# Two cross-attention layers, an MLP and a latent attention: norms by row tiles, early context keys, high halves on ScalarE, rounded maxima

**Profile.** How to read it: one execution, slowest core, us unless ns; L and a number is a source line. 1 busy time by engine, 2 the same in 40 slices (tenths; PEclk the granted TensorE clock), 3 DMA queues, 4 the chain that set the end, 5 groups by cost and what they waited for, 6 DMA issues and landing times.

```text
span 168.6 us, 3013 instructions; the slowest of 8 cores (164.1 to 168.6 us)
## 1 busy us (share of the span) xinstructions
PE 151.0 (90%) x1122; PEld 115.8 (69%) x1122; DVE 103.4 (61%) x211; ACT 84.2 (50%) x155; POOL 74.2 (44%) x97
## 2 busy tenths in 40 slices
PE   6697886999999996999977989969998999989993
PEld 2354564587788865779867469949986675746992
DVE  0542483328984569899686555557888875315841
ACT  3034234333635161654749169944888668363520
POOL 4305666887848983620460790033998000010000
PEclk9999999999999999999997599999999999999999
DMA  4799999999999749999200000000000000000001
GB/s 78 253 313 334 322 294 338 335 331 327 320 296 270 264 111 313 258 336 299 84 0 0 0 0 0 4 0 0 0 0 2 4 0 4 2 0 0 4 0 62
DMA packets 6642, 23.43 MB, mean 139 GB/s; under 512 B 739, under 2 KB 1763, under 8 KB 5988
## 3 DMA queue, kind: packets, MB, share of 16 engines
q1 hardware_dynamic: 6628, 23.24, 43.8%
HBM read 22.98 MB, written 0.26 MB: 138 GB/s over the span
## 4 chain that ended last, share of the span: by engine, by line
PE 46%; issue 17%; POOL 17%; DVE 6%; DMA 6%; ACT 4%; SPq 2%; POOLq 1%; DVEq 0%
PE ps L457 39%; DMA rowc<-in_bo 6%; POOL w_lo L357 5%; POOL rowc L383 5%; POOL bvw L374 3%; PE ps L569 2%; DVE hT_lo L1142 1%; SPq L299 1%; ACT Kst L989 1%; PE ps L525 1%; PE ps L487 1%; ACT gT L984 1%; PE ps L522 1%; DVE pn L1108 1%; DVE pT_lo L1085 1%
## 5 line engine op out<-in xcount | busy, mean ns | idle before, releaser
L383 POOL TENSOR_TENSOR rowc<-rowc,bvw 128x256 f32<-128x256 f32 x32 | 24.5, 767 | 2.3
L374 POOL TENSOR_TENSOR bvw<-ring,consts 128x1024 f32<-128x1024 f32 x8 | 15.2, 1901 | 7.1 <-DMA ring<-in_wo 6.0
L457 PE MATMUL ps<-ring,ctxT 128*64 128x256 f32 x128 | 15.7, 383 | 1.4 <-DMA ring<-in_wk 1.4
L357 POOL TENSOR_TENSOR w_lo<-ring,w_hi 128x2048 fp32r<-128x2048 f32 x3 | 13.7, 4577 | 5.9 <-ACT w_hi L945 5.7
L349 POOL TENSOR_TENSOR rstd<-vareps,mhalf 128x2 f32<-128x2 f32 x4 | 2.8, 708 | 30.6 <-DVE vareps L1283 20.4
L1255 DVE TENSOR_REDUCE mx<-ps 128x2 f32<-128x640 f32 x16 | 13.0, 823 | 1.8 <-PE ps L457 1.3
L457 PE MATMUL ps<-warm 128*128 128x512 bf16 x42 | 12.9, 456 | 1.3 <-POOL warm L336 1.3
L457 PEld LDWEIGHTS ps<-ring,ctxT 128*64 128x64 f32 x128 | 9.1, 136 | 6.5 <-issue 2.0
L457 PE MATMUL ps<-VW_hi,pT_hi 128*128 128x256 f32 x32 | 10.1, 316 | 1.4 <-DVE pT_lo L1085 1.4
L906 ACT ACTIVATE fold_raw<-ps 128x514 f32<-128x514 f32 x8 | 4.8, 597 | 12.5 <-PE ps L457 12.5
L1026 ACT ACTIVATE plat<-ps 128x512 f32<-128x512 f32 x16 | 8.7, 595 | 4.5 <-PE ps L457 4.5
(11 more groups left out here) (177 smaller groups left out, 421.9 us busy)
## 6 DMA issues: line engine op xcount, KB each, us to landing
ring<-in_wq SPq DMA_DIRECT2D x8, 514.0 KB, 20.0
ring<-in_wk SPq DMA_DIRECT2D x8, 512.0 KB, 19.9
ring<-in_wv SPq DMA_DIRECT2D x8, 512.0 KB, 19.6
ring<-in_wo SPq DMA_DIRECT2D x8, 512.0 KB, 19.1
ring<-in_wmlp SPq DMA_DIRECT2D x4, 1024.0 KB, 12.1
l1w<-in_l1w SPq DMA_DIRECT2D x1, 1024.0 KB, 12.6
rows_bc<-in_rows SPq DMA_DIRECT2D x4, 128.0 KB, 11.8
x_sb<-in_x SPq DMA_DIRECT2D x1, 256.0 KB, 3.8
```

The source lines that it names most:

```text
L357: nc.gpsimd.tensor_tensor(w_lo[n][:, W_HALF[half]], w_full[n][:, W_HALF[half]], w_hi[n][:, W_HALF[half]].bitcast(F32), ALU.subtract).then_ ...
L374: nc.gpsimd.tensor_tensor(bvw[:], wring(g, "o").rearrange("p (h d) -> p h d", d=D), const("biasv", g * GH, (g + 1) * GH).unsqueeze(2).broa ...
L383: nc.gpsimd.tensor_tensor(rowc[:, g // NG], rowc[:, g // NG], bvw[:, h], ALU.add).then_inc(sem("rowc_done"), 1)
L457: return pe.matmul(o, w, r, start=start, stop=stop, **k)
```

**Timings so far.**

- Time, median of 3 runs: 169.55 us (168.25 to 170.23)
- Time of the profiled execution: 170.41 us
- Its span (first to last instruction, slowest core): 168.6 us
- Spans of cores 0 to 7: 165.8, 168.5, 164.1, 168.5, 166.8, 168.6, 167.6, 165.1 us
- Mean granted TensorE clock of cores 0 to 7: 0.990, 0.980, 1.000, 0.980, 0.990, 0.980, 0.990, 1.000
- TensorE matmul busy: 151.0 us (90%)
- VectorE busy: 103.4 us (61%)
- ScalarE busy: 84.2 us (50%)
- GpSimd busy: 74.2 us (44%)
- DMA: 23.43 MB

**Task.**

```python
def cross_attention(q_in, kv_in):      # H = 16, K = 128
    kh = concat(kv_in @ wk + bk, bias_k); vh = concat(kv_in @ wv + bv, bias_v)
    w = softmax((q_in @ wq + bq) @ kh.T / sqrt(K))
    return (w @ vh) @ wo + bo
x = x + cross_attention(layer_norm(x), ctx)                  # layer 0
x = x + cross_attention(layer_norm(x), ctx)                  # layer 1
lat = x + gelu(layer_norm(x) @ w_fc1 + b_fc1) @ w_fc2 + b_fc2
q = lat @ q_w + q_b                                          # latent block
k, v = split(concat(ctx, lat) @ kv_w + kv_b)                 # 64 + 256 keys
a = softmax(where(mask, q @ k.T / 16, -inf)) @ v
o = rms_norm(a @ out_w + out_b + lat) * postnorm_w
out = gelu(o @ mlp_w1 + mlp_b1) @ mlp_w2 + mlp_b2 + lat
```

**Modification.**

- Third norm: the last group's second row tile is summed in a bank of its own, to which ScalarE and TensorE first move the running sum (`sum_1`). Statistics and root are made for one row tile at a time. The last norm's root is split by row tile too.
- The context's key projection of the latent block moves ahead of the last weighted sum, its value projection stays behind.
- ScalarE writes the high halves of the turned norm straight from PSUM, and then the full rows; VectorE makes only the low halves.
- GpSimd makes the low half of the first MLP weights in four pieces, the last of them behind the softmax of group 7; two adds wait for the second norm.
- ScalarE: two pieces of rounded MLP weights move behind `pt_hi(7)`, and the tables of gelu and exp are loaded at other places.
- The first product of the MLP starts with four hidden chunks in place of two, in another order; warm products are 16, 6, 6 and 7, 4 in place of 14, 3, 5 and 8, 5.
- At the start the first logits stand behind the second group's projections, and x is added to the sum later.
- The latent maxima are written rounded and turned by a product with a rounded identity in place of a float32 transpose.

```diff
-WARM_BANK = (KV, FREE)
+WARM_BANK = (LOG + 1, FREE)
+SUM_1 = KV
...
-AHEAD, EARLY = 4, 2
+AHEAD, EARLY = 4, 4
...
-WARM_UP, WARM_FIRST = 14, (2, 3)
-WARM_NORM, WARM_TURN = (5, 8), 5
+WARM_UP, WARM_FIRST = 16, (2, 6)
+WARM_NORM, WARM_TURN = (6, 7), 4
...
+        mx1 = sb("mx1", [P, ROWS + QT * PAIRS_1 * (P - ROWS)], F32R)
...
-                pool.wait_ge(sem("vareps_done"), n + 1)
-                nc.gpsimd.tensor_tensor(rstd[:], vareps[:], mhalf[:].unsqueeze(1).broadcast_to([P, QT, 1]), ALU.pow
-                                        ).then_inc(sem("rstd_done"), 1)
+                tiles = (slice(0, QT),) if n < LAYERS else (slice(0, 1), slice(1, QT))
+                for tile in tiles:
+                    count = tile.stop - tile.start
+                    pool.wait_ge(sem("vareps_done"), QT * n + tile.stop)
+                    nc.gpsimd.tensor_tensor(rstd[:, tile], vareps[:, tile], mhalf[:].unsqueeze(1).broadcast_to([P, count, 1]),
+                                            ALU.pow).then_inc(sem("rstd_done"), count)
...
+            def low_first(part):
+
+                pool.wait_ge(sem("w_hi_done"), part // 2 + 1)
+                at = slice(part * FC * D // 4, (part + 1) * FC * D // 4)
+                nc.gpsimd.tensor_tensor(w_lo[0][:, at], w_full[0][:, at], w_hi[0][:, at].bitcast(F32), ALU.subtract
+                                        ).then_inc(sem("w_lo_done0"), 1)
...
             root(1)
-            split_bias(5); adds(6); products(7); split_bias(6); adds(7); split_bias(7)
-            low_weights(0, (0,))
+            split_bias(5)
+            pool.wait_ge(sem("hTl_done"), DC * LAYERS)
+            adds(6); split_bias(6); products(7); adds(7); split_bias(7)
+            low_first(0); low_first(1); low_first(2)
+            pool.wait_ge(sem("pn_done"), G)
+            low_first(3)
             root(2)
...
+            nc.gpsimd.tensor_copy(ident_r[:], ident[:]).then_inc(sem("ident_r_done"), 1)
...
@@ -578,11 +596,20 @@
                     pe.wait_ge(sem("z_done"), 2 * QT)
                 for qt in range(QT):
                     rows = slice(qt * P, (qt + 1) * P)
+                    o = ps[:, SUM_1, 0:D] if (g, qt) == (G - 1, 1) else ps[:, AV, qt * D:(qt + 1) * D]
                     for j in range(PAIRS):
                         for n, (p, w) in enumerate(((pT_hi, VW_hi), (pT_lo, VW_hi), (pT_hi, VW_lo))):
-                            ins = mm(ps[:, AV, qt * D:(qt + 1) * D], p[:, g % 2, j, rows], w[:, g % NG, j, :],
+                            ins = mm(o, p[:, g % 2, j, rows], w[:, g % NG, j, :],
                                      False, g % NG == NG - 1 and (j, n) == (PAIRS - 1, 2), skip_group_check=True)
+                    if (g, qt) == (G - 1, 0):
+                        ins.then_inc(sem("sum_0_mm"), 1)
                 ins.then_inc(sem("av_mm"), 1)
...
+            def move_sum_1():
+
+                pe.wait_ge(sem("sum_1_done"), 1)
+                pe.wait_ge(sem("ptl_done"), G - 1)
+                mm(ps[:, SUM_1, 0:D], ident[:], sum_1[:], True, False, skip_group_check=True)
...
-            X()
             keep_warm(WARM_FIRST[1], FOLD + 1)
             pe.wait_ge(sem("const_in"), 16)
-            Bk(0); A(0, "v"); Tw(0); turn_first_values(); C(0); E(0)
-            A(1); Tkv(1); Bk(1); C(1)
+            Bk(0); A(0, "v"); Tw(0); turn_first_values(); C(0)
+            A(1); E(0); Tkv(1); X(); Bk(1); C(1)
...
-            Ft(6); Gv(5); Gv(6); Ft(7); Gv(7)
+            Ft(6); Gv(5); Gv(6); Ft(7); move_sum_1()
...
+            def context_keys():
+
+                pe.wait_ge(sem("l1w_in"), 16)
+                pe.wait_ge(sem("vwl_done"), G)
+                for m in range(DC):
+                    for c in range(DC):
+                        mm(ps[:, CB, m * T:(m + 1) * T], kw[:, c, m * P:(m + 1) * P], ctxT[:, c, :], c == 0, c == DC - 1)
+
+            def context_values():
+
+                for e in range(2):
+                    for c in range(DC):
+                        ins = mm(ps[e * T:(e + 1) * T, CB, DC * T:DC * T + D], ctxT[:, c, :], vw[:, c, :], c == 0, c == DC - 1)
+                ins.then_inc(sem("vc_mm"), 1)
...
-                        pe.wait_ge(sem(f"w_lo_done{n}"), 1)
+                        pe.wait_ge(sem(f"w_lo_done{n}"), 1 if n else 4)
...
-                            pe.wait_ge(sem("kvraw_done"), G)
+                            pe.wait_ge(sem("xb_done"), 1)
...
-                for m in range(DC):
-                    for passes in (FC1_PASSES[:2], FC1_PASSES[2:]):
-                        for f in range(EARLY):
-                            fc1(f, m, passes)
+                for f in range(EARLY):
+                    fc1(f, 0, FC1_PASSES[:2])
+                for pair in (range(EARLY // 2), range(EARLY // 2, EARLY)):
+                    for f in pair:
+                        fc1(f, 1, FC1_PASSES[:2])
+                    for f in pair:
+                        for m in range(DC):
+                            fc1(f, m, FC1_PASSES[2:])
...
-            context()
+            context_keys(); Gv(7); context_values()
             mlp(0)
...
                 pe.wait_ge(sem("mx_done"), QT * (i + 1))
+                if i == 0:
+                    pe.wait_ge(sem("ident_r_done"), 1)
                 for qt in range(QT):
                     n = QT * i + qt
-                    ins = pe.transpose(ps[:, TURN_MAX[qt], N1:N1 + P], mx1[:, n * (P - ROWS):n * (P - ROWS) + P], ident[:])
+                    ins = mm(ps[:, TURN_MAX[qt], N1:N1 + P], mx1[:, n * (P - ROWS):n * (P - ROWS) + P], ident_r[:])
                 ins.then_inc(sem("mxt_mm"), 1)
...
@@ -935,10 +970,11 @@
             def turned_norm(n):
                 act.wait_ge(sem("h_mm"), n + 1)
                 first = CONSTS["norm"][0] + n * 2 * DC
-                for m in range(DC):
-                    ins = A_(hT[:, m, :], ps[:, TURN, m * Q:(m + 1) * Q], ACT.Identity,
-                             scale=consts[:, first + m:first + m + 1], bias=consts[:, first + DC + m:first + DC + m + 1])
-                    ins.then_inc(sem("hT_done"), 1)
+                for dst, made in ((hT_hi, "hTh_done"), (hT, "hT_done")):
+                    for m in range(DC):
+                        A_(dst[:, m, :], ps[:, TURN, m * Q:(m + 1) * Q], ACT.Identity,
+                           scale=consts[:, first + m:first + m + 1], bias=consts[:, first + DC + m:first + DC + m + 1]
+                           ).then_inc(sem(made), 1)
...
             kv_out(7); bias_out(6); wk_hi(6); pt_hi(4); vw_hi(6); exp(5); fold_out(7); bias_out(7); wk_hi(7); exp(6)
-            pt_hi(5); w_high(0, 0); w_high(0, 1); vw_hi(7); pt_hi(6); exp(7); w_high(0, 2); pt_hi(7); w_high(0, 3)
+            pt_hi(5); w_high(0, 0); w_high(0, 1); vw_hi(7); pt_hi(6); exp(7)
+            A_(warm_act[:], ones[:, 0:1], ACT.Gelu)
+            act.wait_ge(sem("av_mm"), G - 1)
+            A_(sum_1[:], ps[:, AV, D:2 * D], ACT.Copy).then_inc(sem("sum_1_done"), 1)
+            pt_hi(7); w_high(0, 2); w_high(0, 3)
...
+            A_(warm_act[:], ones[:, 0:1], ACT.Exp)
             act.wait_ge(sem("lat_t_mm"), 1)
             A_(latT[:, 0, :], ps[:, LATB[0], 0:Q], ACT.Copy).then_inc(sem("latT_done"), 1)
...
             q_stacked(0); k_stacked(0, 1)
-            A_(warm_act[:], ones[:, 0:1], ACT.Exp)
...
             x_sum = ps[:, AV, :].rearrange("p (t d) -> p t d", t=QT)
-            norm_source = (x_sb[:], x_sum, x_sum)
+            norm_source = ((x_sb[:, 0], x_sb[:, 1]), (x_sum[:, 0], x_sum[:, 1]), (x_sum[:, 0], ps[:, SUM_1, 0:D]),
+                           (ps[:, YB[0], 0:D], ps[:, YB[1], 0:D]))
...
-            def norm_rows(n):
-                dve.wait_ge(sem("rstd_done"), n + 1)
-                wait(dve, "h_mm", n)
-                for qt in range(QT):
+                V.tensor_scalar(vareps[:], meanvar[:, :, 1:2], LN_EPS, None, ALU.add).then_inc(sem("vareps_done"), QT)
...
+            def tile_stats(n, qt):
+
+                dve.wait_ge(*((sem("av_mm"), G) if qt else (sem("sum_0_mm"), 1)))
+                V.bn_stats(stats[:, qt, :], norm_source[n][qt]).then_inc(sem("stats_done"), 1)
+                dve.wait_ge(sem("stats_done"), QT * n + qt + 1)
+                V.bn_aggr(meanvar[:, qt, :], stats[:, qt, :]).then_inc(sem("var_done"), 1)
+                dve.wait_ge(sem("var_done"), QT * n + qt + 1)
+                V.tensor_scalar(vareps[:, qt], meanvar[:, qt, 1:2], LN_EPS, None, ALU.add).then_inc(sem("vareps_done"), 1)
...
+            def norm_rows(n, tiles=range(QT)):
+                for qt in tiles:
+                    dve.wait_ge(sem("rstd_done"), QT * n + qt + 1 if n >= LAYERS else QT * (n + 1))
+                    wait(dve, "h_mm", n)
                     if n < NORMS - 1:
-                        ins = V.tensor_scalar(z_sb[:, qt, :], norm_source[n][:, qt, :], meanvar[:, qt, 0:1], rstd[:, qt, :],
+                        ins = V.tensor_scalar(z_sb[:, qt, :], norm_source[n][qt], meanvar[:, qt, 0:1], rstd[:, qt, :],
```

(90 more changed lines are left out.)

**After the run.** Run time went down by 3.4%.

The changed kernel takes 163.29 us (median of 4 runs, 162.85 to 165.60) beside 169.89 us of the kernel before on the same chip. The medians lie 6.6 us, or 3.9%, apart; the ratio, worked out without the executions in which some cores ran slower at a lower clock (that of 165.60 us here), is 0.966 with a 95% interval of 0.955 to 0.977. The profiled execution took 163.62 us, its longest span is 161.8 us (core 7).

The account below looks back on a forecast made before the run. The prediction took a serial hand-over from first attention to MLP, not the amount of work, as the bound there. 3.6 us from an earlier first gelu plus 0.9 us of small terms made 4.5 of 169.55: 165.0 us, range 162.6 to 167.8.

Parts of the forecast that it names:

- That the change acts mainly at the hand-over from attention to MLP: Where the first attention ends and its MLP begins: a serial hand-over binds; what it gains, the MLP keeps; 3.6 us.
- GpSimd's later work: At the first gelu: later low weights, with ScalarE's copies, could hold it at 100; with a moved dip, 169.8 us or more.
- The hand-over, 3.6 us to the first gelu: End of first attention: keys fill TensorE's wait, norm and values run together, first gelu at about 97.6 instead of 101.17.
- The clock: In the hand-over: granted clock falls to 0.7 and 0.5, stretching its products; after the change the sum ends at full clock.
- ScalarE busy with weight pieces until 94.6: In the hand-over: about six weight pieces at 0.97 us each after 88.7; turning ends near 94.0, ScalarE free about 94.6.
- ScalarE's high halves and the norm by row tiles: In the hand-over: norm runs beside values; ScalarE writes high halves, then full rows; low halves follow at about 97.1.
- Small terms, 0.9 us: Exponential's table load behind the MLP, shorter turns of the maxima, last norm's high halves: 0.9 us together, an estimate.

**Why the prediction was right in its direction and range, and where its sum was wrong.**

The prediction of 165.0 us, 4.5 us faster, held in direction and range; measured were 163.29 us and 6.6 us. The main cause of the outcome is one that it did not have: GpSimd's work was moved out of the way of VectorE's instructions with two SBUF inputs. With GpSimd's new program alone, added to the kernel before, the time fell from 169.7 to 165.79 us, a ratio of 0.977; 4.0 us, with the fall of the clock gone as well. With GpSimd's old program put back into the changed kernel the ratio was 0.983 in place of 0.966, about 3 us. That the time still lay in the range from 162.6 to 167.8 is owed to the width of the range, as the sum lacked this cause.

**That the change acts mainly at the hand-over from attention to MLP.** On the slowest core this held: of 6.8 us between core 5 before and core 7 after, 4.6 us lie there. On the mean core it did not: 2.9 us of 6.5. What failed is that the sum had nothing for the stretch ahead of it, between the second norm and the last softmax weights, which gave 1.9 us on the mean core and 1.8 on the slowest. Two low halves took 2.44 to 2.99 us beside GpSimd's multiplication of the bias rows and 0.88 us without it, and TensorE waited 1.26 us or more for them. Putting that multiplication behind the next bias split, alone in the kernel before, shortened the stretch by the same 1.9 us. About 0.2 us of this mean is the clock: on core 1 it fell to 0.5 from 67 us on, right behind its wait of 1.47 us for the low halves, and the stretch took 28.17 us there against 26.44 to 26.77 on the other cores. The prediction saw GpSimd's later work only as a risk that its low weights come late; it did not look at whom GpSimd disturbs.

**The hand-over, 3.6 us to the first gelu.** From the start of the last weights to the first gelu core 5 took 15.12 us before; every core takes 10.5 us now: 4.6 us on that core, 2.9 us on the mean core. The runs split the 2.9 us: 1.4 us is the clock, 0.7 us the last weights themselves (1.42 us beside GpSimd's subtraction, 0.69 us with its last piece held back), 0.7 us the early context keys. On core 5 the clock is 3.1 of the 4.6 us, the largest single term of the slowest core. The prediction had the first and the third, not the second.

**The clock.** It said that the fall to 0.7 and 0.5 would go once the keys fill TensorE's wait. The granted clock is indeed 1.0 throughout the stretch afterwards. The keys are enough for this, but not needed. In the changed kernel with GpSimd's old program, where TensorE waits 0.6 us for the last weights and not ahead of the last sum, no core's clock fell in the hand-over; with the keys late again it stays at 1.0 too; and with GpSimd's waits alone in the old kernel, where TensorE still waits 1.41 us ahead of the last sum, it stays as well. Before, TensorE had waited about 0.6 us for the last weights and then 1.41 us for their low half, on all eight cores, and on six of them the clock fell. In the executions compared, 75 of 144 core spans of the kernel before had a mean clock of 0.991 or less; with the first wait gone 1 of 24, with the second filled by warm products 2 of 32. Why two of the eight cores kept their clock with the same waits is open. The 0.7 of the prediction is a mean over a slice: on core 5 the granted clock is 1.00 in 89 to 90 us, 0.50 from 91 to 97 us and 1.00 again from 98 us on. The Trainium skill's "TensorE: Matmul & The Clock Gate" (Part 1) names two states of the gate, a cold one at 1.2 GHz and a warm one at 2.4 GHz; the trace agrees, since 256-column products started 0.12 us apart up to 90.27 us and 0.21 us apart from 90.42 us on.

**ScalarE busy with weight pieces until 94.6.** A small miss. The sum had the turned rows wait about 0.6 us for ScalarE. The six pieces ran from 86.51 to about 92.2 us on core 7, where the turning ended at 92.02, and ScalarE took up the turned rows 0.2 us after it.

**ScalarE's high halves and the norm by row tiles.** The first brought nothing in the middle: 24.73 us with VectorE's copies and GpSimd's waits, 24.91 us in the changed kernel. In the hand-over both together, and the rest but the keys, account for 0.07 us as long as the keys stand late (11.28 against 11.21 us). With the keys early the turning follows the rows directly, so the 0.72 us are the keys' on top of the norm by tiles; the two were not run apart.

**Small terms, 0.9 us.** The exponential's table load, shorter turns of the maxima and the high halves of the last norm were to give this. Measured 0.65 us on the mean core: 0.36 between the two MLPs' first gelus and 0.29 behind the second. Which of them gave it was not run.

**Not forecast and not settled.** The start to the second norm is 1.0 us shorter on the mean core. In the kernel before every core has a wait of 0.70 us for ScalarE's copy of keys and values near 21 us, and none has it in the kernel after, where the first logits stand behind the second group's projections. That was not run alone. The stretch varies by 2.1 us between the cores before, by 2.4 us after and by 4.4 us with the keys late, and its mean lies between 58.4 and 59.2 us in the four profiled executions with the old start and between 57.8 and 59.3 us in the four with the new one. So how much of the 1.0 us the change gave is open.

**What to carry to other kernels.**

Where a VectorE instruction takes longer than its twins of the same shape, look what GpSimd does in that moment, and whether it ends a fixed time behind GpSimd's instruction; a swap of two GpSimd calls or a wait on a slack engine can be worth more than work taken off the critical one. When an idle stretch of TensorE is followed by slow products, price the fall of the clock apart from the work, core by core: the cores that pay most set the time. Take stretches between the same events, averaged over cores, when the front of the kernel waits for memory; and when undoing one guard costs nothing, look for a second one that does the same.

**What the runs showed of the hardware.**

- VectorE's instructions with two SBUF inputs lose far more than GpSimd does when both run: a pair of 128x256 subtractions went from 0.75 or 0.88 us to 2.44 to 2.99, a 128x512 product with a broadcast operand from 0.69 to 1.42 us, while GpSimd's 128x1024 multiplication went from 1.89 only to 1.96 and 2.11 us.
- The loss is the rest of GpSimd's instruction. On all 40 cores of the five kernels in which the 128x512 product met GpSimd's subtraction of weights, it ended 0.54 to 0.56 us behind the end of that subtraction, whether it took 1.04 or 1.45 us.
- VectorE's subtraction with one operand in PSUM was not touched: `VW_lo` of 128x512 took 0.69 us beside GpSimd's adds as without them. The Trainium skill's "GPSIMD Engine Reference" (Key points) says that GpSimd shares its SBUF interfaces with VectorE, with contention for VectorE instructions in a two-port mode or with two SBUF inputs. The traces agree for instructions with two SBUF inputs. The copies to `hT_hi`, with one SBUF input, took 1.02 us a pair beside GpSimd's adds and 0.73 us without; whether they ran in a two-port mode no run shows.
- Whether the clock falls is not a fixed property of the code: with the same waits it fell on six of eight cores in the profiled execution before and not on the other two, and in the eight compared executions with GpSimd's order alone 26 of 64 core spans had a mean clock of 0.991 or less.
